# Token stage and quantised feed-forward of an eight-core language-model tower: low-rank products in row groups, packed token rows, norm and feed-forward as one stage in two column parts

## What was changed

1. The token stage gets ids, mask and the row numbers in one tensor by one transfer. The later transfers (weights) are issued after the embedding table has come.
2. The factors of the low-rank products lie in groups of 16 partitions that begin at 0, 32, 64 and 96, loaded by five transfers. Products 0 to 2 are issued together, and 3 and 4 together; products of a constant stand where single ones stood.
3. In the first attention the lists of work of all engines are in another order; the scales of the weights begin ahead of the maxima.
4. The norm and the quantised feed-forward are one stage. Transposes of weights stand between the steps of the norm, the filling products between the transposes go, and the 704 columns are handled as two parts of 352, each with its own gate, up, silu, product and quantising. Rounding takes two operations of VectorE and one of ScalarE in place of four of VectorE.

```diff
-FILLERS, WAITING = 8, 4
+FILLERS, WAITING, MEANING, SCALING = 10, 4, 4, 3
...
-            pe.wait_ge(lora.merged, lora.in_pieces)
...
-        project(0, 0); project(1, 0); lora_product(0); scores(0, 0); project_v(); project(0, 1); project(1, 1); scores(1, 0)
-        turn_probs(0); turn_probs(1); lora_product(1); scores(1, 1); turn_probs(2); turn_probs(3); turn_probs(4); turn_probs(5)
-        turn_probs(6); values(0, 0); turn_probs(7); turn_probs(8); turn_probs(9); values(1, 0); spread_sums(0); turn_probs(10)
+        project(0, 0); project(1, 0); scores(0, 0); lora_product(0); project_v(); project(0, 1); turn_probs(0); project(1, 1)
+        turn_probs(1); turn_probs(2); scores(1, 0); lora_product(1); turn_probs(3); turn_probs(4); scores(1, 1); turn_probs(5)
+        turn_probs(6); turn_probs(7); values(0, 0); spread_sums(0); turn_probs(8); turn_probs(9); values(1, 0); turn_probs(10)
         turn_probs(11); spread_sums(1); values(1, 1); project_out(0); project_out(1)
...
-        keep_qk(0, 0); keep_qk(1, 0); exps(0, 0); exps(0, 1); keep_v(); keep_qk(0, 1); exps(0, 2); magnitude(0); exps(0, 3)
-        keep_probs_t(0); keep_probs_t(1); keep_qk(1, 1); exps(1, 0); magnitude(1); exps(1, 1); keep_probs_t(2); keep_probs_t(3)
-        magnitude(2); keep_probs_t(4); exps(1, 2); keep_probs_t(5); keep_out(0); keep_probs_t(6); keep_probs_t(7); exps(1, 3)
+        keep_qk(0, 0); keep_qk(1, 0); exps(0, 0); exps(0, 1); magnitude(0); keep_v(); exps(0, 2); keep_qk(0, 1); keep_probs_t(0)
+        exps(0, 3); keep_probs_t(1); magnitude(1); keep_qk(1, 1); keep_probs_t(2); exps(1, 0); magnitude(2); keep_probs_t(3)
+        exps(1, 1); keep_probs_t(4); keep_probs_t(5); exps(1, 2); keep_probs_t(6); keep_probs_t(7); keep_out(0); exps(1, 3)
         keep_probs_t(8); keep_probs_t(9); magnitude(3); keep_probs_t(10); keep_probs_t(11); magnitude(4); keep_out(1)
         magnitude(5); magnitude(6)
...
-        lora_v(); lora_sum(0); maxima(0, 0); maxima(0, 1); scales(0); maxima(0, 2); maxima(0, 3); scales(1); maxima(1, 0)
-        maxima(1, 1); levels(0); scales(2); levels(1); maxima(1, 2); scales(3); maxima(1, 3); invert(0); lora_sum(1); levels(2)
-        invert(1); divide(0); levels(3); divide(1); levels(4); attend(0); attend(1)
+        scales(0); maxima(0, 0); maxima(0, 1); scales(1); maxima(0, 2); maxima(0, 3); lora_sum(0); scales(2); levels(0)
+        maxima(1, 0); maxima(1, 1); levels(1); levels(2); maxima(1, 2); maxima(1, 3); lora_sum(1); invert(0); scales(3); divide(0)
+        invert(1); levels(3); divide(1); levels(4); attend(0); attend(1)
...
-        scaling(0); scaling(1); unscale(0); scaling(2); unscale(1); scaling(3); unscale(2); unscale(3); unscale(4)
+        scaling(0); scaling(1); unscale(0); unscale(1); unscale(2); scaling(2); scaling(3); unscale(3); unscale(4)
...
-    ids = ph.sb("ids", [ROWS, S], I32)
+    token_rows = ph.sb("token_rows", [ROWS, 2 * S + 1], I32)
+    ids, mask_i, iota = token_rows[:, 0:S], token_rows[:, S:2 * S], token_rows[:, 2 * S:2 * S + 1].bitcast(F32)
...
-        sp.dma_start(mask_i[low, :], dram["mask"].unsqueeze(0).broadcast_to([V, S])).then_inc(got_mask, 16)
-        sp.dma_start(ids[:, :], dram["x"].unsqueeze(0).broadcast_to([ROWS, S])).then_inc(got_ids, 16)
+        sp.dma_start(token_rows[:, :], dram["token_rows"]).then_inc(got_rows, 16)
         for sem, pieces in early:
             for d, source in pieces:
                 sp.dma_start(d, source).then_inc(sem, 16)
...
+        sp.wait_ge(got_emb, 16)
...
-        dve.wait_ge(got_mask, 16)
+        dve.wait_ge(got_rows, 16)
+        dve.tensor_scalar(features[:, :], ids, iota, None, ALU.is_equal).then_inc(one_hot, 1)
         dve.tensor_copy(mask[low, 1:S + 1], mask_i[low, :]).then_inc(masks, 1)
-        dve.wait_ge(got_ids, 16)
-        dve.wait_ge(consts_ready[0][0], consts_ready[0][1])
-        dve.tensor_scalar(features[:, :], ids[:, :], iota[0:ROWS, :], None, ALU.is_equal).then_inc(one_hot, 1)
...
         first.keep_variance(dve)
+        lora.sums(dve, [0, 1])
         dve.wait_ge(gained, KD)
         first.scale(dve)
-        lora.sums(dve, [0])
         dve.wait_ge(offset_ready, 1)
         second.centre(dve)
-        lora.sums(dve, [1])
+        lora.sums(dve, [2])
         second.keep_variance(dve)
-        lora.sums(dve, [2, 3])
+        lora.sums(dve, [3, 4])
         second.scale(dve)
...
+        fill(FILLERS)
...
-        keep_warm(pe, warm_ps, norms.c["full"], norms.c["full"][:, :], WAITING)
+        fill(2)
         pe.wait_ge(got_emb, 16)
...
-        lora.products(pe, [0])
-        pe.wait_ge(table_kept, 1)
-        pe.wait_ge(windowed, 1)
-        for m in range(KD):
-            pe.matmul(out_ps[:, m, 0:S], table[:, m * P:(m + 1) * P], features[:, :], start=True, stop=True).then_inc(fused, 1)
         pe.wait_ge(filled, 2)
         pe.wait_ge(*consts_ready[0])
         for k in range(KD):
             mm = pe.matmul(small_ps[:, 0, D:D + 1], ones[:, :], beta[:, k:k + 1], start=(k == 0), stop=(k == KD - 1))
         mm.then_inc(beta_summed, 1)
+        fill(1, out_ps[:, 0, 0:P])
+        lora.products(pe, [0, 1, 2])
+        pe.wait_ge(table_kept, 1)
+        pe.wait_ge(windowed, 1)
+        for m in range(KD):
+            pe.matmul(out_ps[:, m, 0:S], table[:, m * P:(m + 1) * P], features[:, :], start=True, stop=True).then_inc(fused, 1)
+        fill(1, norm_ps[:, S:S + P])
         first.variance(pe)
-        lora.products(pe, [1])
+        fill(WAITING)
         first.spread(pe)
+        fill(SCALING)
...
         pe.wait_ge(norms.scaled, KD * (first.use + 1))
         second.mean(pe)
-        lora.products(pe, [2])
+        lora.products(pe, [3, 4])
         second.variance(pe)
-        lora.products(pe, [3])
+        fill(WAITING)
         second.spread(pe)
-        lora.products(pe, [4])
+        fill(SCALING)
...
+        a = [[factors[rows, at + k * P:at + (k + 1) * P] for k in range(n)] for rows, at, n in self.DOWN]
+        b = [factors[rows, at:at + n] for rows, at, n in self.UP]
+        self.parts = [[(0, a[0][0], b[0])], [(0, a[1][0], b[1])], [(0, a[2][0], b[2])], [(0, a[1][1], b[1])], [(k * D, a[3][k], b[3]) for k in range(KD)]]
         self.in_pieces = len(self.parts)
...
+    GROUPS = [slice(i * L0_PAD, i * L0_PAD + RANK) for i in (0, 1, 2, 3, 0)]
+    DOWN_COLS, UP_COLS = (1, KD, 1, KD, L0_INNER // P), (L0_INNER, L0_INNER, L0_INNER, D, D)
+    AT = (0, 0, 0, 0, P + L0_INNER)
+    DOWN = [(rows, at, n) for rows, at, n in zip(GROUPS, AT, DOWN_COLS)]
+    UP = [(rows, at + n * P, m) for rows, at, n, m in zip(GROUPS, AT, DOWN_COLS, UP_COLS)]
+    HOMES = [(rows, at, at + n * P + m) for rows, at, n, m in zip(GROUPS, AT, DOWN_COLS, UP_COLS)]
...
+    norm = NormOf(norms, src, lambda k: tokens(dst, k), gu_ps[:, 0, 0:S], gu_ps[:, 1, 0:S])
...
+            for f in range(f0, f1):
+                _, rows, tiles = fills[f]
+                if f in (0, n_gate, n_up):
+                    pe.wait_ge(weights.quantised, weights.chunks_of((1 + (f >= n_gate)) * QFT * D if f < n_up else raw.shape[-1]))
+                wait(pe, w_kept, f - 1)
+                for t, tile in enumerate(tiles):
+                    w = tile.shape[0]
+                    mm = pe.transpose(h_ps[0:rows, f % 2, t * w:(t + 1) * w], tile, ident[0:w, 0:w])
+                mm.then_inc(w_turned, 1)
...
+        def gate(n):
             pe.wait_ge(xq_kept, n + 1)
+            pe.wait_ge(w_kept, n_gate)
+            for c in range(2):
+                wait(pe, silu_ready, 2 * n + c - 1)
+                for k in range(KD):
+                    mm = pe.matmul(gu_ps[:, c, 0:HF], xq_t[:, n, k, :], gate_t[:, k, c * HF:(c + 1) * HF], start=(k == 0), stop=(k == KD - 1))
+                mm.then_inc(gate_ready, 1)
...
         begin(pe, after)
+        norm.mean(pe)
+        turn_weights(0, 2)
+        norm.variance(pe)
+        turn_weights(2, 4)
+        fill(gu_ps[:, 3, 0:S], 1)
+        norm.spread(pe)
+        turn_weights(4, n_gate)
         turn_x(0)
         turn_x(1)
-        pe.wait_ge(weights.quantised, weights.chunks_of(2 * QFT * D))
-        for f in range(n_up):
-            turn_weights(f)
-            keep_warm(pe, gu_ps[:, 3, 0:S], ident, tokens(src, 0), 1)
+        turn_weights(n_gate, n_up)
+        fill(gu_ps[:, 3, 0:S], 2)
         turn_xq(0)
-        gate_up(0)
-        keep_warm(pe, x_ps[:, 0, 0:S], ident, tokens(src, 0), 5)
-        begin(pe, weights.done)
-        for f in range(n_up, len(fills)):
-            turn_weights(f)
+        fill(gu_ps[:, 3, 0:S], 1)
+        gate(0)
+        up(0)
         turn_xq(1)
-        gate_up(1)
-        keep_warm(pe, x_ps[:, 1, D:D + S], ident, tokens(src, 0), 4)
-        down(0)
-        keep_warm(pe, x_ps[:, 1, D:D + S], ident, tokens(src, 0), 8)
-        down(1)
+        gate(1)
+        up(1)
+        turn_weights(n_up, len(fills))
+        turn_h(0, 0)
+        turn_h(0, 1)
+        fill(x_ps[:, 1, D:2 * D], 2)
+        down(0, 0)
+        down(0, 1)
+        fill(x_ps[:, 1, D:2 * D], 5)
```

(232 more changed lines are left out.)

133 lines of the change are left out of this document (45 added, 88 removed).

## The computation

```
h = token_stage(x, mask)            # embeddings + windowed features, fused, layer norm; width 256
h = h + lora_attention(norm(h))     # 16 heads of 16; y = x @ w.T + (x @ a.T @ b.T) / 16, rank 16
h = h + quantised_ffn(norm(h))
h = h + attention(norm(h))          # 16 heads of 64
for i in range(6):                  # not touched by the change
    h = h + local_attention(shift(h)); h = h + geglu_ffn(norm(shift(h)))

def fp4_quant_dequant(x):           # blocks of 16 values
    scale = max(max(abs(xb)) / 6.0, 1e-12)
    q = GRID[searchsorted(MID, abs(xb / scale))] * sign(xb) * scale
def fp4_linear(x, w): return fp4_quant_dequant(x) @ fp4_quant_dequant(w).T
def quantised_ffn(x):               # 256 -> 704 -> 256
    hid = silu(fp4_linear(x, w_gate)) * fp4_linear(x, w_up)
    return fp4_linear(hid, w_down)
```

## The kernel as it stood

| | before |
|---|---|
| median of three runs | 579.05 us (577.9 to 668.02) |
| profiled execution, its own time | 578.09 us |
| span of the slowest core in it | 576.3 us (all cores 572.9 to 576.3) |
| token stage, up to the first product of the attention | 0 to 34.9 us |
| first attention | 34.9 to 76.8 us |
| norm | 76.8 to 82.8 us |
| quantised feed-forward | 82.8 to 125.2 us |
| wide attention and tower | 125.2 to 576.3 us |
| TensorE, VectorE, ScalarE, GpSimd busy | 544.7, 368.5, 317.5, 175.1 us |

### One profiled run, no edit

One profiled execution on the slowest core, in us unless ns is written; L12 is line 12 of the kernel. 1 busy time (PEld: TensorE's weight loads), 2 busy tenths in 40 slices (PEclk: granted clock), 3 DMA queues, 4 the chain that ended last, 5 costly groups with the idle time before them and its releaser, 6 DMA issues.

```text
span 576.3 us, 11995 instructions; the slowest of 8 cores (572.9 to 576.3 us)
## 1 busy us (share of the span) xinstructions
PE 544.7 (95%) x4378; PEld 411.0 (71%) x4378; DVE 368.5 (64%) x1237; ACT 317.5 (55%) x957; POOL 175.1 (30%) x208
## 2 busy tenths in 40 slices
PE   7898789888998899999999999999999999999997
PEld 4576676665665546996589757985699658965796
DVE  3229866635555289637983598458953897269833
ACT  1109833213555238853795279735884389537962
POOL 1023421001000068105721374125710671147300
PEclk9558899999999999999999999999999999999999
DMA  8950000006100022541427040814063223505100
GB/s 239 336 179 2 1 1 1 1 0 226 67 2 1 0 110 77 154 167 40 137 72 242 8 157 23 260 59 156 20 198 125 78 98 110 202 1 168 26 2 19
DMA packets 15554, 54.28 MB, mean 94 GB/s; under 512 B 9631, under 2 KB 10744, under 8 KB 12920
## 3 DMA queue, kind: packets, MB, share of 16 engines
q1 hardware_dynamic: 15173, 52.90, 28.5%
q10 hardware_dynamic: 323, 0.61, 0.5%
HBM read 50.10 MB, written 0.26 MB: 87 GB/s over the span
## 4 chain that ended last, share of the span: by engine, by line
PE 86%; DVE 8%; ACT 2%; issue 1%; DMA 1%; POOL 1%; SPq 0%; DVEq 0%; POOLq 0%; ACTq 0%
PE lay_proj_ps L848 5%; PE lay_proj_ps L860 5%; PE lay_turn_ps L975 5%; PE lay_val_ps L921 4%; PE lay_score_ps L887 4%; PE lay_pt_ps L901 4%; PE lay_turn_ps L871 4%; PE lay_proj_ps L934 4%; PE lay_acc_ps L934 4%; PE lay_acc_ps L848 4%; PE lay_score_ps L848 3%; PE lay_proj_ps L975 3%; PE lay_acc_ps L983 3%; PE lay_proj_ps L983 3%; PE lay_pt_ps L860 2%; PE lay_score_ps L975 2%
## 5 line engine op out<-in xcount | busy, mean ns | idle before, releaser
L1238 POOL TENSOR_TENSOR lay_rnorm<-lay_rnorm,expo 128x8 f32<-128x8 f32 x48 | 86.0, 1791 | 4.0
L1041 ACT ACTIVATE lay_probs<-lay_probs,lay_neg_max 128x128 f32<-128x128 f32 x192 | 74.8, 397 | 1.6 <-DVE lay_neg_max L1113 1.6
L1113 DVE CUSTOM_DVE_ANT_0 lay_probs<-lay_score_ps,local_mask,lay_rnorm 128x128 f32<-128x128 f32 x192 | 54.8, 347 | 5.3 <-PE lay_score_ps L887 5.3
L1242 POOL TENSOR_TENSOR lay_qk<-lay_qk,lay_rnorm 128x256 f32<-128x256 f32 x48 | 32.6, 678 | 54.5 <-DVE lay_qk L1159 53.2
L1137 DVE TENSOR_REDUCE lay_ssq<-lay_sq 128x8 f32<-128x512 f32 x48 | 32.7, 681 | 17.6 <-ACT lay_sq L1024 17.4
L232 POOL TENSOR_TENSOR tower_norm_rstd<-tower_norm_var,expo 128x2 f32<-128x2 f32 x5 | 3.5, 705 | 121.0 <-DVE tower_norm_var L227 87.7
L1252 POOL TENSOR_TENSOR lay_rstd<-lay_var,expo 128x1 f32<-128x1 f32 x12 | 6.6, 550 | 103.4 <-DVE lay_var L1174 103.4
L1041 ACT ACTIVATION_READ_ACCUMULATOR lay_probs<-lay_probs,lay_neg_max 128x1 f32 x192 | 37.5, 195 | 0.0
L1121 DVE TENSOR_TENSOR lay_probs<-lay_probs,lay_inv_sum 128x512 f32<-128x512 f32 x48 | 33.8, 704 | 1.6
L871 PEld LDWEIGHTS lay_turn_ps<-start_consts,lay_qk 128*128 128x128 f32 x192 | 22.6, 140 | 16.8 <-issue 13.4
L848 PE MATMUL lay_proj_ps<-att,xr 128*128 128x512 f32 x72 | 33.9, 592 | 0.0
(11 more groups left out here) (286 smaller groups left out, 1327.1 us busy)
## 6 DMA issues: line engine op xcount, KB each, us to landing
att<-in_w SPq DMA_DIRECT2D x5, 3072.0 KB, 13.5
w_ff<-in_w_ff SPq DMA_DIRECT2D x6, 2176.0 KB, 9.4
att<-in_w SPq DMA_DIRECT2D x5, 1024.0 KB, 7.0
tower_l<-in_l_w SPq DMA_DIRECT2D x1, 4096.0 KB, 30.1
att<-in_w SPq DMA_DIRECT2D x1, 4096.0 KB, 16.2
lay_v_shift<-lay_v_sb SPq DMA_DIRECT2D x24, 128.0 KB, 2.3
tower_raw<-in_w_quant SPq DMA_DIRECT2D x1, 2240.0 KB, 18.9
tower_spare<-in_l_w SPq DMA_DIRECT2D x1, 1792.0 KB, 10.8
```

The source lines that it names most:

```text
L1041: act.activation(probs[:, b % SLOTS, u, j, :], probs[:, b % SLOTS, u, j, :], ACT.Exp, bias=neg_max[:, b % SLOTS, u, j:j + 1], scale=-1.0, ...
L1113: dve.tensor_tensor_reduce(probs[:, b % SLOTS, u, j, :], score_ps[:, j, u * P:(u + 1) * P], mask[:, t, :], rnorm[:, g, t, head:head + 1], ...
L1238: pool.tensor_tensor(rnorm[:, g, t, :], rnorm[:, g, t, :], expo[:, :], ALU.pow).then_inc(rnorm_ready.sem, 1)
```

## Measured

Faster: a run takes 3.0% less time than it did.

| | before | after |
|---|---|---|
| median of the runs | 578.47 us | 560.67 us |
| profiled execution, its own time | 578.09 us | 561.07 us |
| span of the slowest core in it | 576.3 us | 559.3 us |
| spans of all cores | 572.9 to 576.3 us | 549.0 to 559.3 us |
| first attention begins, slowest core / median of cores | 35.0 / 34.6 us | 28.5 / 26.3 us |

The ratio after to before is 0.9695, 95% interval 0.9651 to 0.9739: faster by 17.8 us by the medians of the table. The range of 555 to 572 us around the forecast of 563.5 us holds it. (In some executions part of the cores show a lower granted clock than the others behind the feed-forward; what follows compares the executions without it, whose medians are 577.9 us before and 560.3 us after, or the cores without it, called undisturbed, and the stages before that point.)

What follows compares the result with a forecast made beforehand. TensorE was taken to end nearly every wait in the first 125 us, often with filling. Token stage 2, first attention 3 and feed-forward 10.5 us made 15.5 us off 579, giving 563.5 us, range 555 to 572.

Steps and rivals of the forecast that it cites:

- Feed-forward, forecast 10.5 us: Norm and feed-forward: filling pairs go, some transposes move into the norm, VectorE runs nearly without a gap; 10.5 us off.
- 4.5 us up to the first gate product: Between norm and gate product: 10.3 us before, quantising half the tokens with transposing and copying 6; 4.5 us off.
- Behind it 6 us were counted: Gate product to feed-forward's end: 32 us before, TensorE's own list still needs about 26 us; 6 us off.
- Token stage, forecast 2 us: Before the first attention: sooner packed rows and one low-rank product replaced by shorter filling; 2 us off in sum.
- Up to the product of the table with the one-hot rows 1 us was counted: Token stage: packed rows come sooner, but table's product ends at about 11 us and three low-rank products stand ahead; 1 us.
- Behind it 1 us was counted, for the last low-rank product: Between norm and attention: the last low-rank product, 2.00 us, goes and a shorter filling replaces it; 1 us off.
- The clock, named as an upside: From 14.4 to 28.8 us, clock at 0.50: denser work may lift it earlier, some 5 us more off.
- the likeliest case: Whole kernel: 563.5 us, without the clock's upside; chance of faster by over 2% 0.70.
- First attention, forecast 3 us from the earlier scales: First attention: VectorE nearly idle at its start, 2.2 us of scales on the chain twice; scales ahead of maxima save 3 us.
- The way to slower: First attention and feed-forward: rearranged waits idle TensorE, clock stays low, 40 us of products take half longer; 595 us, slower 0.05.

## Looking back

### Why the prediction was right, and which of its steps missed

The kernel got 17.8 us faster, 560.67 for 578.47 us, where 15.5 us were forecast. The main cause is the stage that merges the norm with the quantised feed-forward: it took 38.6 us in place of 48.5 us on seven of eight cores, and with it as the only change it took 38.6 us on every core, with spans some 10 us shorter on the four cores that kept their clock behind it. What went there is filling, products that nobody reads: 6.9 us of them in place of 18.0 us. On the slowest core 8.2 us came from this stage, 6.5 us from the token stage and 3.6 us from the first attention, and 1.3 us were lost behind them. With the token stage alone changed the kernel took 7.1 us less (570.5 for 577.6 us), which holds what that stage does for the attention behind it. That the total came out within 2.3 us is partly luck, since the terms missed in opposite ways: the token stage brought three times its 2 us, the feed-forward of the slowest core less than its 10.5 us.

- **Feed-forward, forecast 10.5 us: right in size, 9.9 us.** It was counted as 4.5 us up to the first gate product, from filling between the transposes and from transposes moved into the norm (10.3 us less 6, which is 4.3 us); measured 16.89 to 12.35 us from the attention's last addition, that is 4.5 us. Behind it 6 us were counted, down to the 26 us of TensorE's own list; on the cores at full clock it took 26.3 us in place of 31.6 us, 5.3 us less. The slowest core got only 8.2 us of the 9.9, since its clock read 0.68 from 91 to 96 us, where another core read 1.00 in the same place of the stage with the same idle time (0.9 of 5 us). What tipped one and not the other was not tried, nor was which part of the merged stage brings how much.

- **Token stage, forecast 2 us: the step that missed.** On the slowest core it shortened by 6.5 us, by the median of the cores by 8.3 us. Both of its terms were too small.
  - Up to the product of the table with the one-hot rows 1 us was counted, since the table's own product ended at 11 us and three low-rank products now stood ahead. It began 3.8 us sooner (medians 14.6 and 10.7 us). TensorE had stood still for 2.7 to 3.4 us ahead of it: VectorE came to the table only at 14.0 us on the slowest core, behind features that waited for the constants. With those free that wait was gone, and the three low-rank products ahead took 1.13 us together. The early token rows are 1.5 us of it: with the one-hot rows held back for the constants again, that product began 1.5 us later, and the kernel took 558.9 and 559.1 us, no more than with them early. The other 2.3 us go with constants that land by 6.6 us in place of 9.1 us. The changed kernel issues the weights' transfers only after the table has come; whether that is why was not tried.
  - Behind it 1 us was counted, for the last low-rank product; the others were to give way to fillings of about their length. By the median this part shortened by 4.5 us (20.0 to 15.5 us). On the slowest core four low-rank products of 2.00 us each stood on its chain before, and one pair with 2.01 us and fillings of 2.7 us after. The clock is not needed for most of it: without the fillings, at clock 0.50 on all cores, this part took 16.9 us. Putting the low-rank factors back into one row group cost 1.8 us at the attention's start and 1.6 us in the time, the latter with overlapping intervals.

- **The clock, named as an upside and left out of the sum, was inside the likeliest case.** Before, the granted clock was at its lower level, 0.50, on all cores from 14.4 to 28.8 us; in the changed kernel three cores hold 0.98 to 1.00 there and the others 0.64 to 0.76. With the products of a constant taken out of the token stage it was 0.50 on all eight again, and the kernel took 564.1 us, 3.8 us more, where the forecast had named some 5 us. The two intervals (0.9722 to 0.9795 and 0.9651 to 0.9739 of before) overlap a little, but the attention's last addition, 3.6 us later by the median core, says the same: 1.2 us of that came before the attention and the rest in it, where the first products took 5.2 to 6.5 us in place of 3.6 to 3.9 us. The Trainium skill, "TensorE: Matmul & The Clock Gate", Part 1, says that "the default state is throttled, and activity releases the throttle"; this case's rows agree as far as the fillings go: without them TensorE was busy 8.5 of 14.4 us on the slowest core and at 0.50, with them 12.4 us on core 0 and at 1.00. Busy time alone does not tell the level, though, since the kernel before was busy 12.9 of the same 14.4 us on its slowest core and stayed at 0.50; 4.1 of those us were products 16 rows deep, where the changed kernel has mostly products of the full 128 rows, and whether that is the difference was not tried. The same fillings cost time on a core whose clock falls all the same: 1.81 and 0.88 us of them stand on the slowest core's chain. Fillings and row groups were not taken out together, so their 3.8 and 1.6 us cannot be added up to a share of the 7.1 us of the token stage.

- **First attention, forecast 3 us from the earlier scales: right in size, its source shown only in part.** It shortened by 3.6 us. By the median of the cores 0.8 us of that was there with the token stage alone, and the other 2.8 us came with the new order, which was not tried alone. On the slowest core's chain the scales of the weights, some 2.2 us a time, stood three times before and twice after.

- **What the forecast did not see: a new wait and a wider spread.** VectorE now waits for the weights and the mask ahead of the first norm's scaling; on the slowest core that transfer ends at 16.9 us and TensorE stands for 3.4 us. The cores, 3.4 us apart before, are 10 us apart now, so the slowest one gets 17.0 us and the fastest 23.9 us. Two things go with it in the trace. On cores 2, 5 and 6 the clock fell at 11 to 12 us, before this wait. On cores 1, 4 and 7 TensorE stood for 3.4, 2.2 and 2.4 us at the wait, and the clock fell behind it, at 17 to 20 us; cores 0 and 3 stood for 0.9 us and kept the clock. With the wait moved behind the second centring no core waited for it, and the attention began at 25.0 to 27.6 us, 2.6 us apart in place of 6.0 us. The median stayed at 26.3 us, since seven of eight cores had then lost the clock by 12.1 us. So the wait may well be a part of the spread, which one such trace does not prove; why the clock falls at 11 to 12 us, and on how many cores, stays open.

- **The way to slower (clock low through attention and feed-forward, 595 us)** did not come about: the clock rose where it was feared to fall. Its sum was off besides: 40 us of products that take half as long again add 20 us, and 579 us with them are 599 us.

### What to carry to other kernels

Where TensorE is shown as busy nearly all the time, sort its chain rows by whether anybody reads the product: filling that stood for another engine's wait is time that can come back when that wait is split or moved and other work takes its place, as 11 us of filling and 9.9 us of the stage did here. Where a stretch shows the low clock level over its whole length on every core, a change that puts other products into that stretch belongs in the sum with the durations that the same instructions have at full clock, not in a remark beside it. Before a transfer is brought forward, look for the next thing in line that its reader waits for: here a lead of 1.5 us in the one-hot rows was gone by the next stage. And count what stands ahead of a product by what its inputs wait for, not by where its own engine is free: TensorE stood still here while VectorE had not yet come to the table.

### What the runs showed of the hardware that was not expected

- Three products of 16 rows and 512 columns in three row groups took 1.13 us together at full clock, the same three in one row group 2.84 us. The Trainium skill, "TensorE: Matmul & The Clock Gate", Part 3, describes such tiles as running at the same time in one array; these rows agree, by a factor of 2.5 for three.
- The same program on eight cores gets different clocks on them in the first 30 us (0.64 to 1.00 from 14.4 to 28.8 us of one execution). The slowest core then sets the time, so a gain at the start is smaller in the metric than in the median core.
